# Masked attention turned from 128 queries by 512 keys to 128 keys by 512 queries, with the expert layers in a block of their own

## The edit

Scores are made with 128 keys on the partitions and a block of 512 queries along the row, so an exponential is already the operand that the weighing needs, and the transposes of exponentials are gone. There are 256 tiles (8 blocks of 512 queries x 32 tiles of 128 keys). The maximum of a query now lies across partitions: VectorE keeps a running maximum over the 32 tiles (`keep`), at the end of a block TensorE turns it, VectorE reduces it and spreads it, and TensorE turns it back into `mb_ps`; only then are the block's scores less their maximum (`centre`) and exponentiated. So scores wait in a ring of 38 slots of SBUF, and weighing runs 37 tiles behind scoring. ScalarE makes each exponential twice (`p_hi` rounded, `p_all` whole); GpSimd takes the difference. Values are stored to HBM by the first stage and streamed back for each block, two tiles a transfer. The first column of the values is set to one, so that row 0 of the weighed values is the sum of the weights; the lost feature is restored through the weights (a normed row sums to zero). The weighed values come out already turned, and are handed to the experts through HBM. The expert layers begin in a new block after attention has ended, with weights and results loaded back, and the first expert's preparation runs ahead of its first layer (`body(-1, here=False, past=False)`). The three loops of attention are unrolled.

```diff
-ROWU = 2 * D + 4
+BLOCKS = E
+KT = NT
+TILES = BLOCKS * KT
+LEAD = 5
+LAG = KT + LEAD
+SLOTS = 38
+AHEAD = 2
+VRING = 3
...
+            # tensor
+                def score(t):
+                    n, k = divmod(t, KT)
+                    if k == 0:
+                        pe.wait_ge(qlo_ready, 2 * n + 2)
+                    wait(pe, masked, t - 2)
+                    ks = slice(k * P, (k + 1) * P)
+                    split_product(nc, s_ps[t % 3][:, :], [(lnT_hi[:, d, ks], lnT_lo[:, d, ks]) for d in range(KD)],
+                                  [(q_hi[:, n % 2, d], q_lo[:, n % 2, d]) for d in range(KD)]).then_inc(score_done, 1)
+                def weigh(x):
+                    n, k = divmod(x, KT)
+                    i = x // 2
...
+                    pe.wait_ge(phi_ready, x + 1)
+                    for d in range(KD):
+                        for part in range(2):
+                            at = part * D + d * P
+                            nc.tensor.matmul(u_ps[d][:, :], v_in[:, i % VRING, x % 2, at:at + P], p_hi[:, x % 3],
+                                             start=k == 0 and part == 0, stop=False)
+                    pe.wait_ge(plo_ready, x + 1)
+                    for d in range(KD):
+                        last = nc.tensor.matmul(u_ps[d][:, :], v_in[:, i % VRING, x % 2, d * P:(d + 1) * P], p_lo[:, x % 2],
+                                                start=False, stop=k == LASTS)
+                    last.then_inc(pv_done, 1)
...
+                for t in range(STEPS):
+                    n, k = divmod(t, KT)
+                    if t < TILES:
+                        score(t)
+                    if n > 0 and k == 0 and n <= BLOCKS:
+                        turn_tops(n - 1)
+                    if n > 0 and k == 2 and n <= BLOCKS:
+                        spread_tops(n - 1)
+                    if t >= LAG:
+                        weigh(t - LAG)
+                    ended = ends_block(t)
+                    if ended is not None:
+                        add_up(ended)
+                add_up(BLOCKS - 1)
...
+            # vector
+                def centre(y):
+                    n, k = divmod(y, KT)
+                    if k == 0:
+                        dve.wait_ge(spread_done, n + 1)
+                    dve.wait_ge(masked, y + 1)
+                    nc.vector.tensor_tensor(scores[:, y % SLOTS], scores[:, y % SLOTS], mb_ps[:, :], ALU.subtract).then_inc(centred, 1)
+                def mask(t):
+                    dve.wait_ge(score_done, t + 1)
+                    dve.wait_ge(bias_ready, t + 1)
...
+                    nc.vector.tensor_tensor(scores[:, t % SLOTS], s_ps[t % 3][:, :], bias[:, t % 2], ALU.add).then_inc(masked, 1)
+                def keep(t):
...
+                    nc.vector.tensor_tensor(top_keys[:, :] if k == LASTS else kept_ps[:, :], kept_ps[:, :], scores[:, t % SLOTS],
+                                            ALU.max).then_inc(kept, 1)
...
+                for t in range(STEPS):
+                    n, k = divmod(t, KT)
+                    ended = ends_block(t)
+                    if ended is not None:
+                        take_second(ended)
+                    if n > 0 and k == 1 and n <= BLOCKS:
+                        pick_top(n - 1)
+                    y = t - LAG + AHEAD
+                    if 0 <= y < TILES:
+                        centre(y)
+                    if t < TILES:
+                        mask(t)
+                        keep(t)
...
+            # scalar
+                def exponentials(y):
+                    act.wait_ge(centred, y + 1)
+                    wait(act, pv_done, y - 2)
+                    nc.scalar.activation(p_hi[:, y % 3], scores[:, y % SLOTS], ACT.Exp, scale=SCALE).then_inc(phi_ready, 1)
+                    wait(act, plo_ready, y - 1)
+                    nc.scalar.activation(p_all[:, y % 2], scores[:, y % SLOTS], ACT.Exp, scale=SCALE).then_inc(pall_ready, 1)
...
+            # gpsimd
+                def bias_of(t):
...
+                    nc.gpsimd.tensor_scalar(bias[:, t % 2], adj8[:, t // 4 % 2, t % 4 * CH:(t % 4 + 1) * CH], -MASKED, MASKED,
+                                            ALU.mult, ALU.add).then_inc(bias_ready, 1)
+                def low_weight(y):
+                    pool.wait_ge(phi_ready, y + 1)
+                    pool.wait_ge(pall_ready, y + 1)
+                    wait(pool, pv_done, y - 1)
+                    nc.gpsimd.tensor_tensor(out=p_lo[:, y % 2], in0=p_all[:, y % 2], in1=p_hi[:, y % 3].bitcast(fp32),
+                                            op=ALU.subtract).then_inc(plo_ready, 1)
...
             # experts
         def bodies(eng, body):
+            body(-1, here=False, past=False)
             body(0, past=False)
...
-                        if j == 0:
-                            turn_results(n, 0)
                         if j == 1:
                             project(n, 0)
                             project(n, 1)
-                            turn_results(n, 1)
...
+                def extra_values(n):
...
+                        for r, row in enumerate((gvc_b, bev_b)):
+                            nc.gpsimd.tensor_scalar(kt_part[:, r], row[:, :], coef4[:, 1 + r, tt:tt + 1], 0.0,
+                                                    ALU.mult, ALU.add).then_inc(ktpart_ready, 1)
+                        pool.wait_ge(ktpart_ready, 8 * n + 2 * tt + 2)
+                        nc.gpsimd.tensor_tensor(out=kt[:, tt], in0=kt_part[:, 0], in1=kt_part[:, 1], op=ALU.add).then_inc(kt_ready, 1)
```

More of the change, by code:

```diff
@@ L99, in gnn_moe_kernel @@
[L99 to L113, removed]
@@ L138, in gnn_moe_kernel @@
[L138 to L147, removed]
@@ L148, in gnn_moe_kernel @@
[L148 to L156, removed]
@@ L181, in kblocks @@
             return ap.rearrange("(k p) n -> p k n", p=P)
+        ident = sb("ident", [P, P])
+        wes_b = sb("wes_b", [P, D])
+        wg_b = sb("wg_b", [P, D])
+        lnT_at = nc.sbuf_base
+        lnT_hi = sb("lnT_hi", [P, KD, N], fp32r)
+        lnT_lo = sb("lnT_lo", [P, KD, N], fp32r)
+        slots_at = nc.sbuf_base
+        SLOT = CH * 4
+        rings_at = slots_at + SLOTS * SLOT
+        scores = nc.alloc_sbuf_tensor_at("scores", [P, SLOTS, CH], fp32, offset=slots_at)
+        rings = region(rings_at, nc.sbuf_usable_end)
@@ new lines, in gnn_moe_kernel @@
+        p_hi = rings("p_hi", [P, 3, CH], fp32r)
+        p_all = rings("p_all", [P, 2, CH])
+        p_lo = rings("p_lo", [P, 2, CH], fp32r)
+        uT_at = rings_at + 7 * SLOT
+        uT = rings("uT", [P, KD, CH])
+        uT_low = nc.alloc_sbuf_tensor_at("uT_low", [P, KD, CH], fp32r, offset=uT_at)
+        uT_high = rings("uT_high", [P, KD, CH], fp32r)
+        top_keys = rings("top_keys", [P, CH])
+        top_spread = rings("top_spread", [P, TG, P])
+        early_end = rings_at + 7 * SLOT + 2 * 2 * SLOT + 2 * SLOT
@@ new lines, in gnn_moe_kernel @@
+        q_at = early_end
+        q_raw = rings("q_raw", [P, 2, KD, CH])
+        q_lo = nc.alloc_sbuf_tensor_at("q_lo", [P, 2, KD, CH], fp32r, offset=q_at)
+        q_hi = rings("q_hi", [P, 2, KD, CH], fp32r)
+        v_in = rings("v_in", [P, VRING, 2, 2 * D], fp32r)
+        adj8 = rings("adj8", [P, 2, 4 * CH], uint8)
+        bias = rings("bias", [P, 2, CH])
+        mxt = rings("mxt", [P, D])
+        dotted = rings("dotted", [P, 2, D])
+        extras = rings("extras", [P, 2, 2, TG])
+        extra_top = rings("extra_top", [P, 2, TG])
@@ new lines, in gnn_moe_kernel @@
+        w_high = tail("w_high", [P, 4, KD, D], fp32r)
+        gv_b = tail("gv_b", [P, D])
+        attc_b = tail("attc_b", [P, D])
+        a = region(slots_at, slots_at + TAIL * SLOT)
+        xg = a("xg", [P, 2, TG, D])
+        lnf = a("lnf", [P, 2, TG, D])
+        mg_raw_at = slots_at + 2 * 2 * TG * D * 4
+        mg_lo = a("mg_lo", [P, 2, KD, CH], fp32r)
+        mg_raw = nc.alloc_sbuf_tensor_at("mg_raw", [P, 2, KD, CH], fp32, offset=mg_raw_at)
+        mg_hi = a("mg_hi", [P, 2, KD, CH], fp32r)
@@ new lines, in gnn_moe_kernel @@
+        wq_in = a("wq_in", [P, 2, KD, D])
+        wgv_in = a("wgv_in", [P, KD, D])
+        qw = a("qw", [P, KD, D])
+        qw_hi = a("qw_hi", [P, KD, D], fp32r)
+        qw_lo = a("qw_lo", [P, KD, D], fp32r)
+        q_out = a("q_out", [P, KD, CH])
+        st6 = a("st6", [P, TG, 6])
+        mv = a("mv", [P, 2, TG, 2])
+        veps = a("veps", [P, TG])
+        mhalf = a("mhalf", [P, TG])
+        rstd = a("rstd", [P, 2, TG])
+        lng = a("lng", [P, KD])
+        lnb = a("lnb", [P, KD])
@@ new lines, in gnn_moe_kernel @@
+        xsum = a("xsum", [P, KD, NG])
+        xtotal = a("xtotal", [P, KD])
+        xbar_c = a("xbar_c", [P, KD, P])
+        lnb_c = a("lnb_c", [P, KD, P])
+        ones = a("ones", [P, P])
+        share = a("share", [P, P])
+        blv_row = a("blv_row", [1, D])
+        wlv0_b = a("wlv0_b", [P, D])
+        a2 = region(rings_at, early_end)
+        vst = a2("vst", [P, 2, TG, 2 * D], fp32r)
```

(195 more changed lines are left out.)

797 lines of the change are left out of this document (325 added, 472 removed).

## What the kernel has to compute

```python
s  = where(adj, (masked_x @ Wlq) @ (ln(x) @ Wlk).T / 16, -1e9)
top = max(max(s), global_score, extra_score)              # per query
res = softmax-weighted sum of ln(x) @ Wlv + blv, gV, masked_x @ Wev + bev
x  = x + maximum(res, masked_x)
xf = ln(x); xa = ln(xf)*g @ attn_w.T + attn_b + xf
h  = gelu(xa_e @ fc1_e.T + b1_e); y = h @ fc2_e.T + b2_e   # expert e of 8
x  = x + gelu(y @ next_w.T + next_b)
```

## Baseline

| | before |
|---|---|
| median of three runs | 1241.9 us |
| profiled execution, span | 1237.6 us |
| TensorE (PE) busy | 1173.4 us, 95% |
| VectorE (DVE) busy | 782.8 us, 63% |
| ScalarE (ACT) busy | 550.7 us, 44% |
| GpSimd (POOL) busy | 458.5 us, 37% |
| mean DMA rate | 81 GB/s |

### One profiled run, no edit

One profiled execution on the slowest core, in us unless ns is written; L12 is line 12 of the kernel. 1 busy time (PEld: TensorE's weight loads), 2 busy tenths in 40 slices (PEclk: granted clock), 3 DMA queues, 4 the chain that ended last, 5 costly groups with the idle time before them and its releaser, 6 DMA issues.

```text
span 1237.6 us, 21869 instructions
## 1 busy us (share of the span) xinstructions
PE 1173.4 (95%) x6524; PEld 1003.3 (81%) x6524; DVE 782.8 (63%) x1750; ACT 550.7 (44%) x981; POOL 458.5 (37%) x512
## 2 busy tenths in 40 slices
PE   4679999999999999999999999999988999999997
PEld 3557888888888888888888888888877887888886
DVE  6985555655556555565555555555577777877773
ACT  4534433344333443333433334433445565565654
POOL 4552223222232222322222322223237466655661
PEclk9799999999999999999999999999999999999999
DMA  7551111101111111111111111111346354454511
GB/s 231 176 148 33 56 34 34 47 34 55 34 34 46 34 55 34 34 42 38 48 42 34 42 38 43 46 34 42 99 163 195 99 177 151 163 195 131 174 69 51
DMA packets 70476, 100.15 MB, mean 81 GB/s; under 512 B 5936, under 2 KB 45872, under 8 KB 70448
## 3 DMA queue, kind: packets, MB, share of 16 engines
q1 hardware_dynamic: 70448, 99.81, 25.3%
HBM read 74.56 MB, written 16.84 MB: 74 GB/s over the span
## 4 chain that ended last, share of the span: by engine, by line
PE 76%; DVE 10%; issue 4%; ACT 2%; POOL 1%; DVEq 0%; ACTq 0%; POOLq 0%
PE u_ps L1269 19%; PE u_ps L1270 10%; PE s_ps L42 10%; PE s_ps L40 10%; PE s_ps L41 9%; PE pt_ps L1284 9%; DVE cst L953 2%; DVE xf L966 1%; DVE xn L966 1%; DVE h_lo L978 1%; DVE x_next L948 1%; DVE resm L943 1%; PE h_ps L40 1%; PE y_ps L40 1%; PE y_ps L42 1%
## 5 line engine op out<-in xcount | busy, mean ns | idle before, releaser
L1269 PE MATMUL u_ps<-v_sp,p_hi 128*128 128x512 f32 x1024 | 370.5, 397 | 2.6 <-DVE p_lo L878 2.6
L1121 ACT ACTIVATE p_hi<-pt_ps 128x512 fp32r<-128x512 f32 x256 | 153.2, 598 | 425.1 <-PE pt_ps L1284 425.1
L878 DVE TENSOR_TENSOR p_lo<-pt_ps,p_hi 128x512 fp32r<-128x512 f32 x256 | 176.9, 691 | 247.3 <-ACT p_hi L1121 245.6
L1270 PE MATMUL u_ps<-v_sp,p_lo 128*128 128x256 f32 x1024 | 287.7, 281 | 0.0
L783 POOL TENSOR_SCALAR bias<-adj 128x1024 f32<-128x1024 uint8 x126 | 132.9, 1055 | 405.3 <-DVE tops L885 391.3
L1269 PEld LDWEIGHTS u_ps<-v_sp,p_hi 128*128 128x128 f32 x1024 | 192.4, 188 | 48.9 <-DVE p_lo L878 3.5
L40 PE MATMUL s_ps<-lnT_hi,q_hi 128*128 128x512 f32 x512 | 221.7, 433 | 1.1 <-PEq L197 1.1
L885 DVE CUSTOM_DVE_ANT_0 scores<-s_ps,bias 128x512 f32<-128x512 f32 x256 | 176.3, 689 | 56.2 <-PE s_ps L42 55.9
L42 PE MATMUL s_ps<-lnT_hi,q_lo 128*128 128x512 f32 x512 | 202.0, 395 | 0.0
L41 PE MATMUL s_ps<-lnT_lo,q_hi 128*128 128x512 f32 x512 | 201.2, 393 | 0.0
L1270 PEld LDWEIGHTS u_ps<-v_sp,p_lo 128*128 128x128 f32 x1024 | 193.2, 189 | 9.5
(11 more groups left out here) (178 smaller groups left out, 1822.8 us busy)
## 6 DMA issues: line engine op xcount, KB each, us to landing
adj<-in_adj SPq DMA_DIRECT2D x64, 256.0 KB, 2.8
raw<-in_wffn SPq DMA_DIRECT2D x32, 512.0 KB, 4.6
u_scratch<-u_out SPq DMA_DIRECT2D x32, 258.0 KB, 2.4
u<-u_scratch SPq DMA_DIRECT2D x16, 516.0 KB, 4.7
xg<-in_x SPq DMA_DIRECT2D x8, 512.0 KB, 4.8
mg_raw<-in_mxT SPq DMA_DIRECT2D x8, 512.0 KB, 3.9
q_scratch<-q_out SPq DMA_DIRECT2D x16, 256.0 KB, 4.0
q_in<-q_scratch SPq DMA_DIRECT2D x32, 128.0 KB, 2.4
```

What stands on the lines that cost most here:

```text
L878: nc.vector.tensor_tensor(p_lo[:, c % 2], pt_ps[c % 2][:, :], p_hi[:, c % 2].bitcast(fp32), ALU.subtract).then_inc(plo_ready, 1)
L1121: nc.scalar.activation(p_hi[:, c % 2], pt_ps[c % 2][:, :], ACT.Copy).then_inc(phi_ready, 1)
L1269: nc.tensor.matmul(u_ps[:, :], p_hi[:, c % 2, js], v_sp[:, c * TG + j, :], start=c + j == 0, stop=False)
L1270: last = nc.tensor.matmul(u_ps[:, 0:D], p_lo[:, c % 2, js], v_sp[:, c * TG + j, 0:D], start=False, stop=c * TG + j == NT - 1)
```

## A guess before measuring

The prediction took TensorE to bound attention and summed -111 (transposes), +10 (fill and drain), +16 (block ends), +25 (head of the experts) and -7 (results no longer turned) to -67 us, so 1175 us, range 1130 to 1225.

## Measured

The kernel now needs 4.4% less time.

The turned kernel took 1186.33 us (median of four runs, 1184.52 to 1187.55) against 1241.93 us for the kernel before: a ratio of 0.9562, interval 0.9538 to 0.9586, 55.6 us faster. The forecast was 1175 us.

What follows compares the result with a forecast made beforehand.

Steps and rivals of the forecast that it cites:

- What bounds attention: Attention: TensorE sets the pace at 2.8 us a tile; VectorE's passes 2.1, ScalarE 1.15 and GpSimd 2 us fit under it.
- the way to a slower kernel that the forecast named: Attention's middle tiles: VectorE passes at 1009 ns set a 3.2 us pace, kernel near 1280 us; chance of slower 0.09.
- The tile: Each of 256 attention tiles: TensorE needs 2.8 us, and transposes of 0.43 us go, saving 111 us in all.
- Fill, drain and block ends: Attention's ring filling and draining loses 10 us; eight block ends lose about 2 us each, 16 us.
- the 10 us: Ring filling and draining, 37 tiles each: VectorE and GpSimd need about 1.5 us a tile against TensorE's 1.4.
- the block ends: Eight ends of attention blocks: turned maxima and short waits cost about 2 us each, 16 us.
- the forecast's terms: Attention alone: -111 us for transposes, +10 for the ring filling and draining, +16 for block ends.
- The head of the experts: First expert's preparation, now alone after attention with TensorE idle: 40 us exposed where about 15 were, 25 more; largest loss.
- The expert layers: Experts no longer turn results, about 1 us each: 7 us back.
- the direction: Whole kernel: faster, by 67 us; chance 0.87, against same 0.04 and slower 0.09.

## Review

### Why the prediction held, and which of its steps missed

**The main cause is shown.** The kernel became faster because TensorE, which paces every tile, no longer transposes the exponentials. With four float32 transposes put back into each of the 256 tiles of the turned kernel and nothing else changed, it took 1307.8 us instead of 1186.3: 121.4 us. That is more than twice the 55.6 us by which the change was faster; at this price the other parts of the change gave back about 66 us.

**What bounds attention: right.** The forecast had TensorE set the pace and the other engines fit under it. In the middle of the turned kernel, from the first weighing to the last score, TensorE is busy in all 606.0 us. VectorE's three passes of 128x512 took 677 to 699 ns (691 forecast), ScalarE's two exponentials 1.25 us (1.15 forecast), GpSimd's two operations 1.95 us (2 forecast). The Trainium skill, in "GPSIMD Engine Reference", Specifications, says that GpSimd's path to SBUF is shared with VectorE and contends with VectorE instructions that have two SBUF inputs. The trace agrees: the three passes, each with one operand in PSUM, kept their 0.69 us with GpSimd busy 74% of the time, while the expert layers' difference of two SBUF operands took 0.98 us. So the way to a slower kernel that the forecast named, passes at 1009 ns and 1280 us in all, did not come about.

**The tile: right in kind, mis-sized.** Forecast were 2.8 us a tile, 0.43 us less for the transposes and 111 us saved, from rounded shares of the chain. The timeline's step from tile to tile is 3.23 us before and 2.72 us after, so 131 us over 256 tiles. Put back alone, the transposes cost 0.48 us a tile: 0.44 for the four and the longer first matmul behind them (436 ns in the mean against 392), the rest a few ns on each of the other matmuls. The last 0.03 us of the step lies in the weighing, which took 1.41 us a tile in eight matmuls before and, with the transposes put back, 1.38 in six (start to start in the timeline); why was not tried. Here the kernel did 20 us better than forecast.

**Fill, drain and block ends: right in sum, not in their reason.** While the ring of waiting scores fills, TensorE makes 38 tiles of scores alone, and while it drains it weighs 38 alone. Against 2.72 us a tile in the middle and half of that at the ends, the fill lost 6.3 us (58.0 less 38 times 1.36), the drain 8.2 (59.9 less the same) and the middle, with six of the eight block ends, 13.0 (606.0 less 218 times 2.72), 2.2 us an end. That is 27.6 us, forecast 10 for fill and drain and 16 for the block ends. But the forecast had VectorE and GpSimd stretch each tile of the ends to 1.5 us. The trace shows tiles of 1.36 us there: TensorE waited 0.6 us for VectorE's scores in the fill and 1.2 for GpSimd in the drain. The 14.5 us hold the other two block ends, 2.2 us of waiting for a load of values in the drain, and 3.6 us at the start of the fill at the lower of TensorE's two levels (granted clock 0.50; its matmuls began 0.43 us apart instead of 0.23). That the 10 us came out nearly is luck; the block ends were forecast rightly. The kernel before, with the experts taken out of its last tiles, had 8.9 us of its own beyond 256 times 3.23. So attention alone gained 131 - 28 + 9 = 112 us (835.8 to 723.9), where the forecast's terms give 85.

**The head of the experts: right that it is the largest loss, wrong in size.** The head is the first expert's preparation, from the last weighing to the first expert layer; before, it was woven into the last attention tiles. Forecast were 40 us exposed against 15 before, 25 more. Exposed are 57.7 us, and the weaving had cost the kernel before only 12.9 us, so 45 more. With the experts taken apart alone, in the kernel before, the time rose from 1240.1 us (seven runs of that kernel beside it) to 1280.8 us: 40.6 us for that part of the change. The forecast named the splitting, storing and loading back of the last results, but gave them no size of their own: its 40 us are 12 more than the 28 that the preparation had taken before. They took 26.5: 9 us pass between the last weighing and the new block, and its loads take 17.5 us to land; the serial chain behind them is 31 us. Loading 4 MB of weights during the drain shortened the head only to 52.2 us, so the burst of loads is not the main part.

**The expert layers: wrong sign.** Forecast were 7 us back, since results come already turned. They took 310.3 us instead of 306.3. The step that failed is that the new extra values on GpSimd, 8.2 us of rows for each expert (65.5 us in all), had no term in the sum. With them cut to 2 columns for all experts but the first (the other columns are then missing from the result), which leaves 3.9 us an expert, the layers took 302.5 us and the kernel 1179.0 us: 7.8 of the 11 us of the miss. The trace shows two ways in which they cost time. GpSimd comes late to the low halves of the weights, which then hold 18 us of the layers' chain of waits; and VectorE's maximum and addition of the residual, each with both operands in SBUF, take 1036 and 1085 ns instead of 693 and 692. How the 7.8 us divide between the two was not tried.

**The start: not foreseen.** The first score came 11.2 us later. The values are now stored to HBM in this stage, which moved 25.97 MB before the first score where 15.96 MB had been moved in the first 80 us before, and ScalarE waited 21.0 us for stores of queries. TensorE's last wait there, 6.7 us, was for the low half of the first queries on GpSimd. Whether the bytes or the order of the queue cost the time was not tried.

In sum: tiles and attention 27 us better than forecast, head 20 worse, experts 11 worse, start 11 worse. That leaves 15 us, as the profiled executions show (51.9 us faster, forecast 67); by the medians 1186 us came out where 1175 was forecast. The pace of attention and the direction were foreseen; that the total was nearer than its terms, because misses of one side met those of the other, is luck.

### What to carry to other kernels

Where TensorE is busy without a break, find the tile's step in its timeline and ask which instructions in it are not the work itself; choosing the layout in which one product's output is the next one's operand was worth here the whole step of the transposes, since the other engines still fit under the shorter tile. A preparation woven into the tail of another stage can be worth most of its serial length: here 55.5 us were hidden for 12.9. And work moved to an engine that was busy 58% of a stage was not free: 8.2 us for each expert on GpSimd, cut to 3.9 for seven of the eight, gave the expert layers 7.8 us back.

### What the runs showed of the hardware

- A running maximum that reads PSUM and writes the same PSUM bank costs VectorE 699 ns for 128x512, against 687 ns for the mask pass from PSUM to SBUF.
- VectorE's maximum of two SBUF operands of 128x512 took 1036 ns in the mean (at most 1.81 us) beside GpSimd's extra values, and 693 ns with these cut to 2 columns.
- Half the columns are not half the time on GpSimd: the mask of 128x512 took 638 ns, the one of 128x1024 before 1055 ns.
- A transpose's own record says little of its cost. The Trainium skill, in "TensorE: Matmul & The Clock Gate", Part 4 on the transpose, gives about 275 ns for one of 128x128 bf16 in one kernel's context; the records of the float32 ones here are as long, 271 to 273 ns, but four in a row hold the chain for 0.44 us, 110 ns each.
- After 22.4 us of idling in the head TensorE came back at the lower of its two levels: the granted clock was 0.62 from 842 to 846 us, and matmuls of 256 columns began 0.21 us apart (1.2 GHz), then 0.12 us apart from 845.3 us on.

```profile
842.00:846.00 4.00, 4.00 (x23) 4.00 (x24) 0.00 (x0) 0.00 (x0) 1.37 (x3) 0.62 1.03 381
```
